# Four value stores of a graph attention kernel moved to other tiles

### What is the reference?

```
h = relu(layernorm(x)); Wh = h @ W.T                 # values
att = softmax(bn(leaky(bn(Wh@a1 + (Wh@a2)^T))))      # over the 1024 columns
x = x + elu(bn((att * adj) @ Wh))
# layer 1: (1+eps)h + adj@h, two matmuls   layer 2: softmax(h W h^T * adj) @ h   layer 3: adj @ (h W3) + b
```

### What was edited?

A pair (graph, tile) names the turn of SyncE's loop in which a store is issued, and the number names the graph whose values it stores. The stores of graphs 10 to 13 keep their order and their sizes. In a turn, the adjacency load comes ahead of the store. The store of graph 0's inverse sums is issued at (1, 1), that of graph 1's at (2, 1).

```diff
     LAG = 4
-    LATE_STORES = {(0, 2): 10, (0, 6): 11, (1, 2): 12, (1, 6): 13}
+    LATE_STORES = {(0, 0): 10, (0, 3): 11, (1, 3): 12, (1, 5): 13}
     FIRST_EARLY = 4
```

### What does the profiler show before the change?

The page is one execution under the profiler, slowest core; times in us unless marked ns, Lnnn a source line. Parts: engine busy times, 40 slices in busy tenths (PEclk is TensorE's granted clock), DMA queues, the critical chain, the costliest instruction groups (busy, mean ns, idle before and its releaser), DMA issues. The chain is left out here.

```text
span 942.3 us, 15625 instructions; the slowest of 8 cores (929.2 to 942.3 us)
## 1 busy us (share of the span) xinstructions
PE 857.5 (91%) x6000; PEld 522.1 (55%) x6000; DVE 783.9 (83%) x1216; ACT 662.1 (70%) x774; POOL 298.4 (32%) x176
## 2 busy tenths in 40 slices
PE   2799999864979999999999999999949999999998
PEld 2689898752434444444444444444515655766787
DVE  3989858998989999999999889999587865869852
ACT  2789967976768888999888889888254152443640
POOL 2344410003425344434434434434120113323420
PEclk9999999656998999999999999999959999999999
DMA  8389525551798678987788878667040002203001
GB/s 240 98 271 294 197 90 186 156 161 45 266 272 241 185 241 280 293 249 241 229 259 239 259 251 275 235 213 249 11 124 1 23 2 67 87 26 113 1 24 67
DMA packets 59033, 159.29 MB, mean 169 GB/s; under 512 B 5584, under 2 KB 28624, under 8 KB 55376
## 3 DMA queue, kind: packets, MB, share of 16 engines
q1 hardware_dynamic: 56368, 154.11, 50.9%
q0 software_dynamic: 2592, 4.20, 3.0%
HBM read 145.51 MB, written 16.97 MB: 172 GB/s over the span
## 5 line engine op out<-in xcount | busy, mean ns | idle before, releaser
L1413 PE MATMUL c_p_u<-c_masked,wh 128*128 128x512 f32 x904 | 398.4, 598 | 6.7 <-DVE c_masked L1658 5.9
L1413 PEld LDWEIGHTS c_p_u<-c_masked,wh 128*128 128x128 f32 x904 | 171.8, 192 | 212.7 <-issue 197.4
L1362 POOL TENSOR_TENSOR c_acc<-c_acc,c_prob 128x1024 f32<-128x1024 f32 x48 | 135.9, 2831 | 194.6 <-ACT c_prob L1508 136.0
L1508 ACT ACTIVATE c_prob<-c_y,exp_bias,bend_sign 128x1024 f32<-128x1024 f32 x128 | 156.6, 1232 | 28.6 <-DVE c_masked L1658 14.9
L1658 DVE TENSOR_TENSOR c_masked<-c_prob,adjr 128x1024 f32<-128x1024 f32 x128 | 161.0, 1277 | 4.2 <-issue 3.2
L1645 DVE SCALAR_TENSOR_TENSOR c_y<-c_p_e,line_scale,c_y 128x1024 f32<-128x1024 f32 x127 | 156.8, 1266 | 7.5 <-ACT c_y L1490 6.8
L1490 ACT ACTIVATE c_y<-eb,relu_bias,relu_scale 128x1024 f32<-128x1024 f32 x125 | 152.4, 1232 | 1.6
L1362 POOL TENSOR_TENSOR c_acc<-c_prob 128x1024 f32<-128x1024 f32 x16 | 44.4, 2773 | 59.4 <-ACT c_prob L1508 59.4
L1362 DVE TENSOR_TENSOR c_acc<-c_acc,c_prob 128x1024 f32<-128x1024 f32 x48 | 58.5, 1219 | 1.3 <-ACT c_prob L1508 1.2
L2020 POOL TENSOR_TENSOR adjr<-adjr,d_kept 128x1024 f32<-128x1024 f32 x16 | 40.0, 2513 | 56.3 <-DMA adjr<-in_adj 56.3
L188 POOL TENSOR_TENSOR a_rstd<-a_ve,minus_half 128x8 f32<-128x8 f32 x16 | 26.3, 1644 | 51.7 <-DVE a_ve L62 51.5
(11 more groups left out here) (477 smaller groups left out, 1746.5 us busy)
## 6 DMA issues: line engine op xcount, KB each, us to landing
adjr<-in_adj_t SPq DMA_DIRECT2D x128, 512.0 KB, 7.5
wh<-wh_dram SPq DMA_DIRECT2D x14, 1024.0 KB, 10.3
wh_dram<-d_adjt SPq DMA_DIRECT2D x10, 1024.0 KB, 9.0
d_zx<-in_x SPq DMA_DIRECT2D x8, 1024.0 KB, 9.6
eb<-e_dram SPq DMA_DIRECT2D x16, 512.0 KB, 6.6
adjr<-in_adj SPq DMA_DIRECT2D x16, 512.0 KB, 3.4
c_rinv_all<-z_dram SPq DMA_DIRECT2D x15, 512.0 KB, 5.9
b_tb<-tau_dram SPq DMA_DIRECT2D x9, 512.0 KB, 5.0
```

Of the source, the lines that this page charges most:

```text
L1362: e.tensor_tensor(acc[:, b % 2, :], first, prob[:, g % PR, :], ALU.add).then_inc(acc_done, 1)
L1413: mm = e.matmul(p_u[:, o, half(h)], w, p, start=(t == 0 and n < 2), stop=(t == T - 1 and n >= len(terms) - 2), skip_group_check=True)
L1508: e.activation(prob[:, g % PR, :], y[:, g % YR, :], ACT.Exp, bias=shift[:, t, b:b + 1], scale=sg[:, t:t + 1]).then_inc(exp_done, 1)
```

### How fast was the old version?

| what | value |
|---|---|
| time, median of 3 runs | 944.13 us (943.5 to 944.9) |
| profiled execution, its own time | 944.05 us |
| span of the slowest core in it (core 2); all cores | 942.3 us; 929.2 to 942.3 us |
| busy share of the span: TensorE, VectorE, ScalarE, GpSimd | 91%, 83%, 70%, 32% |
| the four stores are issued on core 2 at (us from the span's start) | 234.09, 247.13, 261.51, 273.18 |
| an adjacency load, issue to landing, in 222 to 292 | 3.9 / 7.4 / 12.0 us (least, median, most) |

### What happened to the run time?

Faster: a run takes 0.68% less time than it did.

| | before | after |
|---|---|---|
| time, median of 4 runs each on the same chip | 944.51 us (943.5 to 945.76) | 938.85 us (936.15 to 939.53) |
| ratio of the two, 95% interval | | 0.9932 (0.9908 to 0.9957) |
| profiled execution, its own time; span of its slowest core | 944.05 us; 942.3 us (core 2) | 939.51 us; 937.7 us (core 7) |

The change made the kernel faster by 0.4 to 0.9%. The prediction (940.5 us, 936.5 to 944.5) holds the measured time, and the direction was right.

What follows compares the result with a forecast made beforehand. VectorE was taken to set the pace in attention's first two graphs on core 2, TensorE from graph 2 on. 944.1 - 3.2 (holds) - 0.6 (low clock) = 940.3 us; it predicted 940.5 us, range 936.5 to 944.5.

Steps and rivals of the forecast that it cites:

- The step that carried it: Attention's first two graphs, core 2: VectorE's 3.2 us from both holds passes wholly to TensorE, which is full from graph 2.
- Both holds go, 3.2 us: VectorE's masks of tiles 5 and 7 of graph 1, core 2: both holds of 1.58 us vanish, saving 3.2 us.
- The small store lands 2 or 3 us sooner: SyncE's queue: the 4 KB store of the inverse sums lands up to 2 or 3 us sooner, and loads behind leave sooner.
- The third store behind the load of tile 7 frees that load: SyncE's queue, graph 1: the load for the second held mask no longer queues behind a megabyte; no separate size given.
- The low clock gives back a fifth of 3.5 us, 0.6 us: TensorE in the 15 us after 275, granted clock 0.77: a shorter pause spares a fifth of 3.5 us, taken as 0.6.
- The feared opposite: Third and fourth stores, some 9 us apart, delay loads more; each 1.58 us hold doubles, about 947.3 us; chance of slower 0.08.

### Why was the prediction right?

The step that carried it: VectorE sets the pace in the first two graphs, two masks stand still for late adjacency tiles, TensorE waits for VectorE's row sum, and from graph 2 on TensorE is full, so what VectorE gains there is kept. That is what was measured, counting from the first transfer of attention in SyncE's queue to TensorE's row sums of graph 2. On the core that had been slowest, both holds of 1.58 us went, TensorE's wait fell from 5.51 to 2.38 us, and the row sums of graph 2 came 3.0 us sooner after the start of attention. Over all cores the wait fell from 5.3 to 2.4 us and the row sums came 3.5 us sooner (85.6 to 82.1 us). The kernel went from 944.51 to 938.85 us, a ratio of 0.9932 (0.9908 to 0.9957).

The main cause is the order of the queue around one small store. Before, a 1 MB value store was issued 6.3 to 7.8 us ahead of the 4 KB store of the inverse sums. The last adjacency load issued between the two took 10.1 us in the mean, and the small store landed 0.16 to 0.32 us behind it on every core. SyncE waits for that small store to land before it issues anything else, and stood still for 6.2 us in the mean of the cores; the adjacency loads of tiles 5 and 6 left behind it, at once with the read-back and the third value store, and VectorE had to wait for tiles: each of the 13 masks of graph 1 held by more than 0.3 us began 0.08 us after its tile had landed. With the change, the second store three tiles earlier, the load took 7.0 us and the standstill 2.2 us, and no such mask was held. Three numbers show it:

- with the second store alone moved, from tile 6 to tile 3, the row sums of graph 2 came after 82.6 us and the ratio was 0.9933 (0.9904 to 0.9963); with the first and second moved, 82.2 us and 0.9931, the same as the whole change
- with no store moved, but the wait and the read-back one turn later, so that two adjacency loads went ahead of them, it was 82.7 us: 2.9 of the 3.5 us, with every value store where it was. The whole kernel gained less than half of what the change brought, a ratio of 0.9972 (0.9944 to 0.9999), and two cores lost time later in attention
- with the third store behind the load of tile 7 as well, it was 82.2 us, all of the gain, with a ratio of 0.9940 (0.9905 to 0.9975), though the small store still took 7.8 us in the mean. So it is not the landing time that costs, but what has to wait for it

Point by point:

- "Both holds go, 3.2 us": right for that core. On two others the holds were 4.8 and 5.3 us, one had only 0.4 and one none, so the one core that was read does not stand for all; the mean gain in TensorE's wait was 2.9 us.
- "The small store lands 2 or 3 us sooner": too small. It landed 4.0 us sooner in the mean (6.2 to 2.2), 4.9 on that core. This changed nothing in the sum, since the holds can only go to zero.
- "The third store behind the load of tile 7 frees that load": true of itself, and not needed. With the last two stores moved alone, the standstill stayed at 6.8 us, the hold at tile 7 was gone and the row sums of graph 2 came after 83.4 us, 2.2 us sooner. But with the first two alone all of the gain was there. The two moves mend the same loss from two sides and do not add up.
- "The low clock gives back a fifth of 3.5 us, 0.6 us": the granted clock in the 15 us after 275 went from 0.77 to 0.89 on that core, and it does so too if the 15 us are counted from the start of attention. The stage's gain beyond the shorter wait is 3.5 - 2.9 = 0.6 us in the mean; that this is the clock was not tried by itself. A fifth of 3.5 us is 0.7, and the sum gives 940.3 us where the forecast says 940.5; both slips are small against the range.
- Left out of the sum: later in attention, TensorE had waited again on that core, by 1.45 and 1.56 us at the row sums of two graphs, and twelve graphs took 333.00 us there instead of 328.86. After the change they took 328.86 on that core, but 330.24 on the core that was then the slowest. Between the two slowest cores this stretch makes 2.8 us, nearly as much as the 3.1 us before the row sums of graph 2, and a later start of attention takes 1.4 us back. In the mean of the cores it is 0.8 us. No run shows that this part is owed to the change: with the second store moved later, TensorE's wait in graph 1 was 4.6 us in the mean, near that of before, and no core lost anything later; with the standstill moved one turn, one core lost 4.5 us later (333.40 against 328.86) and another 2.3 us. So the mechanism was right for the first two graphs; that the whole kernel, 5.7 us faster, came out within 1.7 us of the forecast, which counted on 3.6 us, is in part luck.
- The feared opposite, the third and fourth store crowding the loads when they stand close together, did not come: in the first two graphs no mask stood still on any core after the change, though the two stores were 5.8 us apart and not the 9 us expected.

The Trainium skill, in "DMA: Bandwidth & Descriptors", section "Anatomy of one DMA — SWDGE (gpsimd path)", says that most of a small transfer's fixed cost of about 2 us is waiting for the confirmation that it has landed. The figure is for another issue path; the shortest standstills after the change, 1.7 to 1.8 us for 4 KB, are of that size. Its section "Queues, rings and completion order" says that each DMA engine takes up descriptors in the order of its ring; that the small store landed 0.16 to 0.32 us behind the adjacency load issued 3.8 to 4.6 us ahead of it, on every core before the change, agrees with it.

### What carries over to other kernels?

Where one queue issues in order and waits for a transfer to land, look at what stands behind that wait in the program: put the loads that the pacing engine needs next ahead of it, or keep large transfers well ahead of the small one. Either did here; the two together were not run. Compare cores by stretches within each core (entry to a marker, marker to the end), because the slowest core can be another one in each run; here these means over 8 cores told apart what the whole times, with intervals of 0.7%, did not.

### What did the runs show that I had not expected?

- The 4 KB store landed just behind whatever had been issued before it. In the profiles of the eight kernels it landed 0.15 to 0.5 us behind the last earlier transfer to land on 58 of 64 cores, and 0.6 to 1.5 us behind it on the other six. The load that reads it back was issued after 4.1 to 9.3 us where the 1 MB store was 4.2 to 7.9 us ahead, and after 1.7 to 3.4 us where it was 17 us ahead or more.
- Where two adjacency loads of 512 KB were issued right behind the small store, it was read back after 6.9 and 7.8 us in the means of the cores, and the load ahead of it took 10.8 and 11.7 us; where nothing was, 6.2 and 6.8 us, and the load 10.1 and 10.7 us. Whether the later loads slow the earlier ones is not settled by that.
- The profile charges a wait for two things to the engine that ended last by its records. With the last two stores moved alone, a wait of 2.63 us was put down to an exponential that had ended 2.6 us before; it was the wait for a load.
- In steady state attention is a clockwork: 27.4 us from graph to graph (328.86 / 12), and twelve graphs take the same to a hundredth on four cores before the change and on six after it, so that any lost microsecond can be dated.
